# Two lanes of two batches, in one written order of short steps, for an eight-layer transformer stack

## The diff under test

The slots become two lanes of four batches each. The work of a lane is cut into blocks (one stage of one batch), and two batches of the lane take turns in each stage. A lane has three streams of short steps: the main one (matmuls and what stands between them), the tail (residual sum, norm, turning, small routing), and one for context norms ahead of their use. The rules in `may_go` say when a step may stand. A string of digits, one for each step, gives one order for both lanes, and all engines write their parts in this order. The strings are constants that came from a search. There are no hardware loops over batches any more, and no meeting of the engines between batches.

The rows of all batches stay in SBUF, the weights of "attn2" and what follows are loaded over those of "ffn0" when all batches are past that stage, and the context comes already transposed where the raw context is used (once for each batch it is still turned, behind its norm). In "attn1" all 16 heads go through one round of scores, maxima, exponentials and sums where there were four rounds. The divided heads are made in four pieces. VectorE waits for each of its small operations inside a step (`now`). The dummy matmuls are gone. The code of the 64 experts is the same.

```diff
+GROUPS = " ".join(f"s{c} n{c} t{c} av{c}" for c in range(4)) + " sums end0 end1 end2 end3 out"
+NORM = "{0}a {0}b {0}c {0}d "
+TURN = "turn taken"
+def gated_steps(n, added):
+    out = ["u0", "u1"]
+    for g in range(n):
+        out += [f"h{g}"] + [f"a{g - 1}"] * (added and g > 0) + [f"d{g}"] + [f"u{g + 2}"] * (g + 2 < n)
+    return " ".join(out + [f"a{n - 1}"] * added)
+STAGES = {
+    "attn0": ("xa k xb k3 xc v xd turn0 q " + GROUPS,
+              "res free " + NORM.format("n") + TURN + " logits lfree r0a r0b r0c r0d r0e"),
+    "ffn0": (gated_steps(E0, True), NORM.format("n1") + NORM.format("n2") + "n2e " + NORM.format("n3") + TURN),
+    "attn1": ("q k v s n t m av sums end0 end1 end2 end3 out", "res free " + NORM.format("n") + TURN),
+    "mlp1": ("f1a f1b f2a f2b", "res free " + NORM.format("n2") + "n2e " + NORM.format("n3") + TURN),
+    "attn2": ("k k3 v q " + GROUPS, "res free " + NORM.format("n") + TURN),
+    "mlp2": ("f1a f1b f2a f2b", "res free " + NORM.format("n") + TURN),
+    "route1": ("lg gu ra rb rc pos pa pb0 pb1 pb2 pb3 pc glu dn", "res free"),
+    "xattn": ("ca k cb k3 cc v cd xa xb xc xd turn0 q " + GROUPS,
+              "res free " + NORM.format("n") + TURN + " logits lfree r2a r2b gt gfree"),
+    "ffn2": (" ".join(f"p{n}" for n in range(PAIRS)), NORM.format("n") + TURN),
+    "attn3": ("k v q s p av", "res free " + NORM.format("n") + TURN),
+    "ffn3": (gated_steps(3, False), "res free"),
+}
+AHEAD = {"attn2": "za zb zc zd zT zfree"}
+PHASE_A = [["attn0", "ffn0", "attn1", "mlp1"], ["attn2", "mlp2", "route1"]]
+PHASE_C = [["xattn", "ffn2", "attn3", "ffn3"]]
+KINDS = ("main", "tail", "ahead")
+def blocks_of(phase):
+    return [(stage, n) for stages in phase for half in range(2) for stage in stages for n in (2 * half, 2 * half + 1)]
+def streams_of(phase):
+    out = []
+    for s in range(2):
+        for kind in KINDS:
+            names = {"main": lambda g: STAGES[g][0], "tail": lambda g: STAGES[g][1], "ahead": lambda g: AHEAD.get(g, "")}[kind]
+            out.append([(s, stage, n, kind, name) for stage, n in blocks_of(phase) for name in names(stage).split()])
+    return out
...
+def may_go(step, done, state):
+    s, stage, n, kind, name = step
+    blocks = state["blocks"]
+    at = blocks.index((stage, n))
+    first = name == (STAGES[stage][KINDS.index(kind)] if kind != "ahead" else AHEAD[stage]).split()[0]
+    last_of = lambda g, m, k: (s, g, m, k, (STAGES[g][k == "tail"] if k != "ahead" else AHEAD[g]).split()[-1])
+    if kind == "tail" and first and last_of(stage, n, "main") not in done:
+        return False
+    if kind == "main" and first:
+        for g, m in [x for x in blocks[:at] if x[1] == n][-1:]:
+            if last_of(g, m, "tail") not in done:
+                return False
+        if stage in AHEAD and last_of(stage, n, "ahead") not in done:
+            return False
+        for g, m in blocks[max(0, at - 2):max(0, at - 1)]:
+            if last_of(g, m, "tail") not in done:
+                return False
...
+ORDER_A = (
+    "30000003003330333030030303030303030303030303030300033000000100000111303000103131310304333330301431031043043103"
...
+        def run(phase, order, programs):
+            restart()
+            parts = {}
+            for s, stage, n, kind, name in in_order(phase, order):
+                if (stage, kind) in programs:
+                    part = (s, stage, n, kind)
+                    if part not in parts:
+                        steps = programs[stage, kind](lanes[s], 2 * n + s, n)
+                        parts[part] = [steps, next(steps)]
+                    if parts[part][1] == name:
+                        parts[part][1] = next(parts[part][0], None)
...
-            def keep_warm(S, bank, count):
-
-
-                if S is slots[0]:
-                    for _ in range(count):
-                        nc.tensor.matmul(bank[:, 0:224], ident, consts[:, 0:224], start=True, stop=True)
-
...
+            def groups(L, D, wo, free):
                 for c in range(4):
+                    yield f"s{c}"
+                    if c == 0:
+                        L.q_done.wait(pe)
+                        L.v_done.wait(pe)
+                    else:
+                        free.wait(pe)
+                    scores(L, c)
+                    yield f"n{c}"
+                    L.nmax_ready.wait(pe)
+                    (L.nmaxTv_sums if D == 16 else L.nmaxTs_sums).by(
+                        nc.tensor.transpose(L.A[:, 0:TQ], L.nmaxw[:, c, :], ident[0:TQ, 0:TQ]))
+                    yield f"t{c}"
+                    L.nmaxT_ready.wait(pe)
                     if D == 32:
                         for g in range(4):
+                            nc.tensor.matmul(L.heads4[g][0:KP, 0:KJ * TQ], const("shifts")[quarter[g], 0:KP],
+                                             L.nmaxT[quarter[g], 0, :].unsqueeze(1).broadcast_to([32, KJ, TQ]), start=True, stop=False)
+                    for j in range(KJ):
                         for g in range(4):
+                            last = nc.tensor.matmul(L.heads4[g][0:KP, j * TQ:(j + 1) * TQ], L.K[quarter[g], c, j * KP:(j + 1) * KP],
+                                                    L.Q[quarter[g], c, :], start=D == 16, stop=D == 16 or j == KJ - 1)
+                    L.turned_sums.by(last)
...
+            def attn1(L, b, n):
+                yield "q"
+                if n == 0:
+                    pe.wait_ge(w_in["attn1"], 16)
+                L.qs_sums.by(features(L.A, w("q1"), range(4), xnT[b]))
+                yield "k"
+                L.k_sums.by(features(L.B, w("k1"), range(4), ynT[b]))
+                yield "v"
+                if n % 2 == 0:
+                    L.acc_done.wait(pe)
+                L.vv_sums.by(mm(L.O[0:TQ, :], [(ynT[b][:, c, :], w("v1", 2)[:, c, :]) for c in range(2)]))
+                yield "s"
+                L.q_done.wait(pe)
+                L.k_done.wait(pe)
+                L.v_done.wait(pe)
+                for c in range(4):
+                    for g in range(4):
+                        last = nc.tensor.matmul(L.heads4[g][0:TQ, c * TQ:(c + 1) * TQ], L.Q[quarter[g], c, :], L.K1[quarter[g], c, :],
+                                                start=True, stop=True)
+                L.score_sums.by(last)
+                yield "n"
...
-            def then(S, ins):
-                S.vstep.by(ins)
-                yield TURN
-                S.vstep.wait(v)
...
+            def normalise(L, kind, src, dst, name):
+                st, mv, hv, rstd, nt = L.norm[kind]
+                yield f"{name}a"
+                now(v.bn_stats(st[0:TQ, 0, :], src))
+                now(v.bn_aggr(mv[0:TQ, 0, :], st[0:TQ, 0, :]))
+                yield from inverse_std(L, kind, TQ, 1, name)
+                yield f"{name}d"
+                return v.tensor_scalar(dst, src, mv[0:TQ, 0, 0:1], rstd[0:TQ, 0:1], ALU.subtract, ALU.mult)
+            def inverse_std(L, kind, p, n, name):
+                st, mv, hv, rstd, nt = L.norm[kind]
+                hv, y, t = hv[0:p, 0:n], rstd[0:p, 0:n], nt[0:p, 0:n]
+                yield f"{name}b"
```

More of the change, by code:

```diff
@@ L30, with layout @@
 LOWER, UPPER = 0.21231792754821915, 0.5
[L33 to L41, removed]
+PER_LANE = NB // 2
+PAIRS = E2 // 2 + 2
+def layout(fields, at=0):
+    out = {}
+    start = at
     for name, n in fields:
@@ new lines, in went, with state_of @@
+def went(step, done, state):
+    s, stage, n, kind, name = step
+    done.add(step)
+    if name in T_TAKEN or name == "out":
+        state["T", s] = True
+    if name in T_FREED or name == "free" and stage in SUMS_IN_T:
+        state["T", s] = False
+    if kind == "main" and stage in SUMS_IN_T and name in SCORES + WEIGHTED:
+        state["scores", s] = name in SCORES
+def state_of(phase):
+    return {"blocks": blocks_of(phase), **{(what, s): False for what in ("T", "scores") for s in range(2)}}
@@ L174, in build @@
+        quarter = [slice(32 * g, 32 * g + 32) for g in range(4)]
         for s in range(2):
-            S = Slot()
-            S.s = s
-            slots.append(S)
+            L = Lane()
+            L.s = s
+            lanes.append(L)
             def signal(name, step=1):
[L180 to L183, removed]
@@ new lines, in build @@
+            L.slots_ready = L.x_ready = signal("slots_or_x_ready")
+            L.A, L.B, L.O, L.T = L.heads4 = [banks[4 * s + n] for n in range(4)]
+            L.four = bank_all[:, 2048 * s:2048 * (s + 1)].rearrange("p (g n) -> p g n", g=4)
+            f = lambda n, shape, dt=F32: sb(f"{n}_{s}", shape, dt)
+            kv = work(4 * TK + KJ * 512)
+            L.K = kv[:, 0:4 * TK].rearrange("p (c k) -> p c k", c=4)
+            L.V = kv[:, 4 * TK:].rearrange("p (j n) -> p j n", j=KJ)
+            L.V16 = L.V.rearrange("p j (h d) -> p j h d", h=NH)
@@ new lines, in build @@
+            L.xi = nmaxT[0:TQ, 0:DM]
+            L.yT = work(TK)
+            L.xn = work(DM)[0:TQ]
```

(152 more changed lines are left out.)

2024 lines of the change are left out of this document (938 added, 1086 removed).

## What the kernel has to compute

```python
x = x + attention16(norm(x), ctx)             # "attn0": 16 heads of 16, softmax over 375 keys
x = x + eight_gated_experts(norm(x))          # "ffn0": all 8 experts for each row, weighted
x1 = ln1(norm(x)); x1 += self_block(x1)       # "attn1", "mlp1": 16 heads of 32 over 112 rows, mask, GELU
x1 = ln2(x1);      x1 += cross_block(x1, ctx) # "attn2", "mlp2": 16 heads of 32 over 375 keys, GELU
x = x + x1
x = x + moe(norm(x))                          # "route1": 64 experts, top 8, 128 places each, and a shared one
x = x + attention16(norm(x), ctx)             # "xattn"
x = x + (u + top2_of_16(u) + shared(u))       # "ffn2", u = norm(x)
x = x + one_head_attention(norm(x), ctx)      # "attn3"
x = x + gated_int_weights(norm(x))            # "ffn3"
```

## Where the time went without the edit

| what | value |
|---|---|
| median of three runs | 2174.34 us (2165.2 to 2181.66) |
| the profiled execution | 2165.13 us, span 2163.3 us |
| TensorE busy | 1671.2 us (77%) |
| VectorE busy | 1040.4 us (48%) |
| ScalarE busy | 452.3 us (21%) |
| mean granted TensorE clock | 0.878 |

### Profiler output for the unedited kernel

The page is one execution under the profiler, slowest core; times in us unless marked ns, Lnnn a source line. Parts: engine busy times, 40 slices in busy tenths (PEclk is TensorE's granted clock), DMA queues, the critical chain, the costliest instruction groups (busy, mean ns, idle before and its releaser), DMA issues. The chain is left out here.

```text
span 2163.3 us, 36284 instructions
## 1 busy us (share of the span) xinstructions
PE 1671.2 (77%) x14640; PEld 1283.3 (59%) x14640; DVE 1040.4 (48%) x3363; ACT 452.3 (21%) x948; POOL 230.8 (11%) x344
## 2 busy tenths in 40 slices
PE   5888766788766888766788762999569868878787
PEld 3676554676554676554676552888445644655546
DVE  4555254555354555354555350433336446445454
ACT  2113312113311113311113310222220120210211
POOL 0000003000002000002000004333420110300300
PEclk9899887998987898986998986999879889889899
DMA  8000000000000000000000007988410000100400
GB/s 351 12 1 1 2 9 13 1 1 1 2 10 13 1 1 1 2 10 13 1 1 1 2 13 277 288 275 274 129 35 0 28 22 0 47 2 0 50 0 4
DMA packets 50650, 102.42 MB, mean 47 GB/s; under 512 B 9620, under 2 KB 30272, under 8 KB 49616
## 3 DMA queue, kind: packets, MB, share of 16 engines
q1 hardware_dynamic: 40608, 65.38, 9.4%
q0 software_dynamic: 9056, 17.67, 3.5%
q10 hardware_dynamic: 864, 17.64, 2.0%
HBM read 89.45 MB, written 11.43 MB: 47 GB/s over the span
## 5 line engine op out<-in xcount | busy, mean ns | idle before, releaser
L504 PE MATMUL bank<-xnT,W 128*128 128x112 f32 (+1 forms) x2624 | 339.5, 289 | 25.1 <-issue 6.7
L504 PEld LDWEIGHTS bank<-xnT,W 128*128 128x128 f32 (+1 forms) x2624 | 328.8, 203 | 42.6 <-issue 18.2
L1224 DVE TENSOR_REDUCE nmaxw<-bank 112x4 f32<-112x1500 f32 (+1 forms) x128 | 179.3, 1443 | 297.4 <-PE bank L623 297.4
L971 ACT ACTIVATE PT<-bank 125x1344 f32<-125x1344 f32 (+1 forms) x128 | 137.6, 1103 | 297.3 <-PE bank L639 297.3
L504 PE MATMUL bank<-W 128*96 128x128 f32 (+1 forms) x1280 | 182.8, 297 | 3.7 <-DMA W<-in_ed 1.2
L504 PEld LDWEIGHTS bank<-W 128*96 128x96 f32 (+1 forms) x1280 | 160.7, 169 | 19.1 <-DVE W L1475 5.4
L628 PE MATMUL bank<-consts,nmaxw 112*128 112x112 f32 x128 | 43.7, 342 | 126.2 <-DVE nmaxw L1224 126.2
L504 PE MATMUL bank<-W,xnT 128*112 128x512 f32 (+4 forms) x416 | 136.9, 481 | 2.7 <-DVE xnT L1184 2.7
L655 PE MATMUL bank<-PT,kv 125*32 125x112 f32 (+1 forms) x2560 | 117.5, 337 | 17.1 <-ACT PT L971 12.9
L504 PE MATMUL bank<-W,ol 128*112 128x256 f32 x256 | 79.9, 471 | 64.0 <-DVE ol L1247 64.0
L432 POOL COPY slot_all<-slotu 112x8 uint32 x8 | 1.5, 191 | 1186.4 <-DVE slotu L1366 1185.7
(11 more groups left out here) (220 smaller groups left out, 2416.6 us busy)
## 6 DMA issues: line engine op xcount, KB each, us to landing
W<-in_eg SPq DMA_DIRECT2D x64, 384.0 KB, 3.8
W<-in_ed SPq DMA_DIRECT2D x64, 192.0 KB, 4.8
y<-W SPq DMA_DIRECT2D x64, 128.0 KB, 4.7
W<-in_wc SPq DMA_DIRECT2D x1, 6672.0 KB, 27.0
W<-in_wa ACTq DMA_DIRECT2D x1, 6152.0 KB, 18.2
W<-in_wa ACTq DMA_DIRECT2D x1, 4096.0 KB, 29.0
ctx<-in_ctx SPq DMA_DIRECT2D x20, 187.5 KB
W<-in_wa ACTq DMA_DIRECT2D x1, 3584.0 KB, 37.5
```

The costliest lines, as they stand in the source:

```text
L504: last = nc.tensor.matmul(out, l, r, start=n == 0, stop=n == len(pairs) - 1)
L971: S.probs_ready.by(nc.scalar.activation(out, S.four[0:n, :, 0:js * TQ], ACT.Exp))
L1224: S.nmax_ready.by(v.tensor_reduce(S.nmaxw[:, c, 16:128:32], S.four[0:TQ, :, 0:nkeys], AX_X, ALU.max, negate=True))
```

## Forecast, written ahead of the run

The prediction took TensorE to bound the kernel, busy 1671.2 of 2163.3 us. Its sum was 2174 - 280 (first loop) - 48 (last loop) + 40 (new waits) = 1886, given as 1885 us, range 1780 to 2010.

## Measured

Change in run time: -11.5%.

The changed kernel takes 1921.65 us (1918.76 to 1925.2), and the kernel before, measured beside it, 2169.77 us (2162.33 to 2181.66). The ratio is 0.8853, with a 95% interval of 0.8806 to 0.8899. The profiled executions have spans of 1919.6 and 2163.3 us, so 243.7 us are to be found in the two traces.

The account below looks back on a forecast made before the run.

Parts of the forecast that it names:

- their 93.2 us: Both loops: the 472 dummy matmuls go, about 20 us of a first-loop iteration and 11 us in all of the last loop.
- 35 us of idle time: First loop: TensorE's idle time per iteration falls from 81 to 35 us, so an iteration's worth takes 275 us.
- for values: First loop: a TensorE wait of 6.6 us per iteration, among those for steps that both slots reach together.
- the experts as 280 us: Middle part, between the two loops: about 280 us, with its code kept, so the change acts on the loops.
- the last loop as 443 us: Last of three parts: about 443 us before the change, of which 345 us of work stay.
- 280 forecast: First loop: 280 us saved in four iterations, each going from about 345 to 275 us.
- 48 forecast: Last loop: 48 us saved, with 395 us expected after the change.
- The forecast's way to a slower kernel: Whole kernel: clock falls from 0.88 to 0.74, real work takes 1877 us, total about 2200; slower by over 1%: 0.07.
- 40 us for VectorE's single steps, the second set of weights and the straight code: Whole kernel: 40 us added back for waits on each small VectorE step, second weights and straight code.

## Afterwards

### Why the prediction was right, and which of its steps missed

The forecast was 1885 us, within 1780 to 2010 us; the kernel takes 1921.65 us, where it took 2169.77 us. The direction, the engine that bounds the kernel and the kind of the gain (fewer waits of TensorE) were right. Several terms of the sum were off and partly made up for each other. That the total came out within 37 us (1921.65 - 1885) is in part luck.

**The main cause.** The gain comes from the written order of the steps. The changed kernel's own instructions in six other orders took 2109 to 2501 us, where the kernel before takes 2170 us. With both lanes at the same step and each norm and routing chain finished ahead of the next matmuls it took 2451.68 us, and TensorE was idle 793.8 us. With those chains written beside the next block's matmuls and nothing else changed it took 2129.18 us. With the searched placement it takes 1921.65 us, idle 388.4 us, at a mean granted clock of 0.891 instead of 0.797 for the same 13736 instructions. So the order counts twice: once as idle time, and once as the speed of the matmuls. In the profiled executions 529.0 us lie between the first and the last of these orders; 405.4 are idle time (793.8 - 388.4), and 123.6 are busy time of the same matmuls (1654.8 - 1531.2). By the traces' clock records 575.1 us of the busy time lay at the lower granted level (0.5, 1.2 GHz) in the first and 259.9 us in the last. The Trainium skill, "TensorE: Matmul & The Clock Gate", section "Loop structure matters more than you think", says that whether matmuls stay at the full clock is determined by the loop nest; these runs agree, with 0.787 to 0.891 from the order alone.

**The new code alone is not the cause.** The changed kernel does fewer small things (one round in the attention over 112 rows, fewer turnings of the context, no meetings of the engines between batches). The meetings were 33.0 us of TensorE's waits, at the starts of six loop iterations, and they are gone in every order. With each lane's own searched order kept and the lanes simply taken in turn it took 2109.23 us, a ratio of 0.9693 (0.9665 to 0.9721) to the kernel before. So about 3% came with the code and an order that already overlaps norms and matmuls; the step from 2109.23 to 1921.65 us is the placement of the lanes against each other. The other half alone, the searched turns between the lanes with a plain rule inside each, took 2290.36 us. The old order was not run on the new code, so a figure for the code alone stays open.

**The dummy matmuls.** The forecast counted their 93.2 us as time freed on TensorE's path. With them taken out of the kernel before and nothing else changed, it became slower, 2234.89 us or 65 us more, because they had stood in waits (the wait for rows to turn rose from 47.2 to 137.8 us) and the clock fell from 0.878 to 0.831. Put back into the changed kernel they cost 88.3 us, with idle time unchanged. So the credit is real only behind the new order, in which they fill next to no wait; counted by itself it has the wrong sign.

**Idle time was over-credited.** The forecast left 35 us of idle time in what an iteration did, under half of the former. In the first part idle time fell only from 301.5 to 248.0 us, by 18%, and 62 us of it (248.0 / 4) stay for what an iteration did. In the whole run the wait for maxima fell from 126.2 to 70.1 us, that for norms from 47.2 to 13.9 us and that for the divided heads from 64.0 to 12.6 us. The wait that the forecast named "for values" is one for the gated product of a feed-forward expert (line 1259, 1366 in the changed kernel), and it fell only from 26.4 to 18.2 us. Waits for exponentials rose from 12.9 to 38.1 us ahead of the weighted values and from 3.2 to 17.8 us ahead of the sums, and the wait for the routing's masks rose from 3.8 to 11.9 us.

**The parts were cut wrongly.** The forecast took the experts as 280 us from 1440 us on and the last loop as 443 us. The trace of before has the experts from 1335.8 to 1535.2 us and the last part 628.1 us long, and an iteration of 319 us instead of 345 (1292.4 less the 15.9 us of the start, by four). Saved were 150.9 us in the first part (280 forecast) and 92.1 us in the last (48 forecast), 10.4 us in the gap ahead of the experts, less 9.7 us in the experts. One term too large and one too small made the sum look better than its terms.

**The clock.** The forecast's way to a slower kernel (about 2200 us) was a mean clock that falls to 0.74 without dummies and with chained VectorE steps. A fall is real, though not as deep: 0.831 in the kernel before without dummies, and 0.797 with both lanes at the same step and tails first. The searched order has none: 0.891 in all, and 0.95 in the last part where it was 0.87. The sum had no term for the clock. Its size can be estimated from the clock records. Between the orders at the same step with tails first and with tails beside main steps, the busy time at the lower level fell from 575.1 to 447.1 us and all busy time from 1654.8 to 1590.7 us, so each us less at the lower level saved half a us. From the kernel before to the changed one the time at that level fell from 377.0 to 259.9 us, which by this estimate is worth 58.6 us. The real matmuls became 46.8 us shorter, so at an equal clock they would not have become shorter at all.

**The costs added.** The forecast gave back 40 us for VectorE's single steps, the second set of weights and the straight code. Two waits that the trace names make 39.1 us: 27.9 us ahead of the last part, where TensorE waits for a memset of GpSimd that stands behind 16 gathers, and 11.2 us for the second set of weights. But the kernel before had 17.4 us of waits of its own at that start (11.3 and 6.1 us), so 21.7 us are new, and only the weights are a cost that the forecast had named. What VectorE's single steps cost was not measured. That the figures lie close is no proof of the term.

### What to carry to other kernels

Look at what stands between two dependent matmul blocks on every other engine, and write that chain beside matmuls of other data; check it with an order made by a simple rule, since the instructions alone say little (the same ones took 1922 to 2501 us here). What fill instructions are worth depends on the waits around them: take them out and measure again each time the waits change, as the sign can turn (65 us lost in one kernel, 88 us gained in the other). Here two lanes needed both their own order and their places against each other; either half alone was far from the whole (2109 and 2290 us against 1922).

### What was not expected of the hardware

VectorE did the small steps of two independent chains in little more than the time of one: two norms took 3.35 us, where a norm by itself took 2.81 us (241.17 to 243.98 us in the changed kernel). The timeline of the kernel before without its dummies, where the engine turns to the other slot behind each operation (x2 is one operation of each slot):

```profile
196.79 0.75 DVE L1172 BATCH_NORM_STATS2 st<-xo 112x6 f32<-112x256 f32 x2
...
197.67 0.27 DVE L1161 TENSOR_SCALAR hv<-mv 112x1 f32<-112x1 f32 x2
197.86 0.27 DVE L1162 TENSOR_SCALAR rstd<-hv 112x1 int32<-112x1 int32 x2
198.05 0.34 DVE L1165 SCALAR_TENSOR_TENSOR nt<-rstd,hv 112x1 f32<-112x1 f32 x2
198.30 0.28 DVE L1169 SCALAR_TENSOR_TENSOR rstd<-nt,rstd 112x1 f32<-112x1 f32 x2
...
199.41 0.73 DVE L1175 TENSOR_SCALAR xn<-xo,mv,rstd 112x256 f32<-112x256 f32 x2
```

And that of the changed kernel's instructions with both lanes at the same step and tails first (2451.68 us), where each step of a lane waits for its own operations one by one:

```profile
224.51 0.43 DVE L1315 BATCH_NORM_STATS2 st_tail<-x_all 112x6 f32<-112x256 f32 x1
...
225.87 0.15 DVE L1325 TENSOR_SCALAR hv_tail<-mv_tail 112x1 f32<-112x1 f32 x1
226.06 0.15 DVE L1326 TENSOR_SCALAR rstd_tail<-hv_tail 112x1 int32<-112x1 int32 x1
226.25 0.22 DVE L1331 SCALAR_TENSOR_TENSOR nt_tail<-rstd_tail,hv_tail 112x1 f32<-112x1 f32 x1
226.50 0.16 DVE L1335 SCALAR_TENSOR_TENSOR rstd_tail<-nt_tail,rstd_tail 112x1 f32<-112x1 f32 x1
...
229.31 0.86 DVE L1319 TENSOR_SCALAR xo_all<-x_all,mv_tail,rstd_tail 112x256 f32<-112x256 f32 x2
```

In the first, a new pair starts 0.19 to 0.26 us behind the one before it, and two whole norms take 3.35 us, from 196.79 to 200.14. In the second a single operation starts 0.19 to 0.26 us behind the one before it, and two norms take 5.66 us, from 224.51 to 230.17. The changed kernel takes its chains one operation at a time and hides them behind matmuls; its VectorE is busy 1193.2 us against 1040.4, and how much of that comes from this was not measured. The Trainium skill, "VectorE: DVE Perf Modes", section "The DRAIN you can't avoid", describes the next operation as starting when the pipe is empty, with or without a semaphore behind each; it adds that one that is not held starts earlier. The chain agrees with the first, as each operation starts some 0.04 us behind the end of the one before it (225.87 + 0.15, then 226.06), though each also waits for that one's semaphore, so these rows do not tell the two apart. The pairs of independent operations agree with the second, as a pair starts before the one ahead of it has ended (197.67 + 0.27, then 197.86).

That a second lane 40 turns behind made things worse was not expected either: 2451.68 us became 2500.52 us with tails first, and 2129.18 us became 2219.36 us with tails beside main steps. With tails first TensorE's idle time fell by 43.0 us (793.8 to 750.8), but the busy time of the same instructions rose by 91.2 us, from 1654.8 to 1746.0 us, at nearly the same mean clock, 0.797 and 0.787. The mean hides a part of it, as it counts idle time too: of the busy time 575.1 us lay at the lower granted level at the same step, and 678.1 us with the lane behind. By the estimate above (half a us for each) that is 51.5 us of the 91.2. With these halves taken off, the three orders with both lanes at the same step (2451.68, 2129.18 and 2109.23 us) have 1367 or 1368 us of busy time each, and the four with a distance, the searched one among them, 1401 to 1407 us. So a distance seems to cost some 35 to 40 us of busy time by itself, which the searched order pays and more than earns back. Why it does so was not settled.
